# Deformable convolution: bilinear tents made on eight places per axis one unit ahead, stored and reloaded, and spread over 64 places by matmul

**Profiler page.** One profiled execution on the slowest core, in us unless ns is written; L12 is line 12 of the kernel. 1 busy time (PEld: TensorE's weight loads), 2 busy tenths in 40 slices (PEclk: granted clock), 3 DMA queues, 4 the chain that ended last, 5 costly groups with the idle time before them and its releaser, 6 DMA issues.

```text
span 7440.8 us, 166757 instructions
## 1 busy us (share of the span) xinstructions
PE 5410.2 (73%) x58678; PEld 3068.4 (41%) x58679; DVE 4855.7 (65%) x7384; ACT 3470.7 (47%) x5499; POOL 2356.1 (32%) x2465
## 2 busy tenths in 40 slices
PE   3488888876688888882568888886588888888200
PEld 3355555543344444441445555554244444444100
DVE  5247676766788888884417766766678888887221
ACT  1256666642455555551146666663255555554001
POOL 0137777774000000000017777777100000000430
PEclk9799999986899999996789999996799999999555
DMA  3434444422100000001534433431200000001227
GB/s 132 132 96 101 100 101 100 101 57 80 38 14 14 15 15 15 14 16 49 146 103 101 101 96 98 101 94 32 97 13 14 14 14 14 15 15 52 79 72 222
DMA packets 622753, 499.23 MB, mean 67 GB/s; under 512 B 409120, under 2 KB 532000, under 8 KB 604576
## 3 DMA queue, kind: packets, MB, share of 16 engines
q1 hardware_dynamic: 552480, 420.86, 20.0%
q0 software_dynamic: 70144, 76.69, 4.7%
HBM read 337.27 MB, written 134.81 MB: 63 GB/s over the span
## 4 chain that ended last, share of the span: by engine, by line
PE 30%; POOL 16%; issue 14%; DVE 12%; DVEq 8%; DMA 8%; ACT 6%; SPq 4%; PEldq 1%; ACTq 1%; POOLq 0%; PEld 0%
POOL work L510 14%; PE ps L1357 9%; PE ps L1411 5%; PE ps L1289 4%; DVEq L1030 3%; SPq L435 2%; ACT work L715 2%; PE ps L1384 2%; POOL abuf L549 2%; PE ps L1242 2%; PE ps L1394 2%; PE ps L1209 2%; DMA work<-x 1%; DVE work L951 1%; DVE work L945 1%
## 5 line engine op out<-in xcount | busy, mean ns | idle before, releaser
L510 POOL DMA_INDIRECT work<-kv_table,idx_st x2048 | 2047.2, 1000 | 924.8 <-issue 648.8
L715 ACT ACTIVATE work<-ps 128x1024 f32<-128x1024 f32 x1152 | 1187.1, 1030 | 1222.4 <-PE ps L1411 1135.3
L1289 PE MATMUL ps<-work,bbuf 128*128 128x256 f32 x4096 | 1121.7, 401 | 279.2 <-ACT work L633 271.3
L530 POOL COPY small<-bbuf 128x512 f32 (+1 forms) x256 | 157.0, 614 | 2913.8 <-PE ps L1384 2753.0
L1029 DVE TENSOR_SCALAR work<-work 128x1024 f32<-128x1024 f32 x1152 | 795.5, 691 | 313.2 <-ACT work L715 313.2
L1289 PEld LDWEIGHTS ps<-work,bbuf 128*128 128x128 f32 x4096 | 716.7, 194 | 526.3 <-issue 441.9
L1411 PE MATMUL ps<-chan,sel 128*64 128x256 bf16 x9216 | 742.8, 284 | 251.1 <-DMA chan<-bbuf 126.3
L640 ACT ACTIVATE bbuf<-ps 128x512 f32<-128x512 f32 x1024 | 612.8, 599 | 543.1 <-PE ps L1289 480.2
L1033 DVE TENSOR_TENSOR abuf<-work 128x512 f32<-128x512 f32 x1152 | 798.4, 693 | 90.8 <-issue 9.4
L1411 PEld LDWEIGHTS ps<-chan,sel 128*64 128x64 bf16 x9216 | 422.6, 111 | 1038.3 <-ACT work L715 761.8
L1357 PE MATMUL ps<-bbuf,wgt 128*128 (+1 forms) x1152 | 700.3, 693 | 38.3 <-DVEq L265 38.3
(11 more groups left out here) (180 smaller groups left out, 7327.8 us busy)
## 6 DMA issues: line engine op xcount, KB each, us to landing
bbuf<-rows_dram SPq DMA_DIRECT2D x128, 1024.0 KB
kv_table<-work SPq DMA_DIRECT2D x32, 1024.0 KB, 4.4
bbuf<-wpos_dram SPq DMA_DIRECT2D x256, 128.0 KB
work<-kv_table,idx_st POOLq DMA_INDIRECT x2048
chan<-bbuf SPq DMA_DIRECT2D x768, 32.0 KB, 1.8
y_dram<-y_sb SPq DMA_DIRECT2D x65, 256.0 KB, 2.0
abuf<-x SPq DMA_DIRECT2D x8, 2048.0 KB, 13.9
rows_dram<-bbuf SPq DMA_DIRECT2D x32, 512.0 KB, 6.6
```

The lines of the kernel that those rows point to most:

```text
L510: pool.indirect_dma_start(gat[:, u, s, :], None, kv_entries, bass.IndirectOffsetOnAxis(ap=idx_st[:, u, s:s + 1], axis=0))\
L715: act.activation(far[:, j % 2], ps[:, 2 + j % 2 * 2:4 + j % 2 * 2, :].rearrange("p a s -> p (a s)"), ACT.Abs).then_inc(far_ready, 1)
L1289: last = pe.matmul(ps[:, 5 + q % 2, f * UC:(f + 1) * UC], arow[:, v, (2 * q + f) * W:(2 * q + f + 1) * W], hat[:, v, 1, :], start=True, st ...
```

**Timings so far.**

- time, median of 3 runs: 7436.79 us (7436.06 to 7438.73)
- the profiled execution: 7442.56 us, its span 7440.8 us
- busy: PE, DVE, ACT, POOL: 73%, 65%, 47%, 32% of the span
- 2500 to 3300 us (first convolution stage), busy: PE, DVE, ACT, POOL: 693.4, 649.6, 421.2, 41.7 us of 800
- granted TensorE clock there: 0.96 to 0.97
- one unit (from its first distance matmuls to the next unit's): 2610.75 to 2655.99, 45.2 us

**Computes.**

```python
off = conv3x3(x, w_off) + b_off                # 27 channels: 18 offsets, 9 masks
dy, dx, mask = offsets of 9 taps, sigmoid(last 9)
py = hh - PAD + ky + dy;  px = ww - PAD + kx + dx
# v00..v11: the four pixels around (py, px), 0 outside the image
val = v00*(1-wy)*(1-wx) + v01*(1-wy)*wx + v10*wy*(1-wx) + v11*wy*wx
val = val * mask[:, None]
out = jnp.einsum('bckhw,ock->bohw', val, w.reshape(CHO, CHI, K*K)) + b
# then batch norm over the batch, gamma, beta, relu, and the residual
```

**Modification.** The tent of a tap in one axis depends on the place in that axis alone, so it is now made for 8 places per axis and not for 64. For the unit after the present one, in three pieces (8 + 8 + 2 of the 18 rows of taps and axes), TensorE makes the distances, ScalarE takes `Abs` and `Relu(1 - .)`, VectorE multiplies one axis by the mask, and the tents are split in three bf16 parts: ScalarE copies the first and second part, GpSimd does the two subtractions. Each piece goes to DRAM and comes back in another layout (`hats`). In the 18 steps TensorE spreads these over the 64 places with a matrix of ones, ScalarE copies the y half (512 columns) to SBUF, and VectorE multiplies it by the x half straight from PSUM (512 columns). The mask spreading and its ScalarE copies are gone, and the values are copied out of PSUM by VectorE and ScalarE, half each. The offsets are made and split two units ahead, the split in four portions between steps 11 and 14. `hat2` lies over weights of the attention, which are loaded again for g = 1. GpSimd's copies of image tiles now stand among its subtractions, in program order.

```diff
+STEPS = [[(j // 4, j % 4 * 2 + m) if j < 16 else (j % 2 * 2 + m, K2 - 1) for m in range(2)] for j in range(ND)]
+PIECE_END = (8, 16, ND)
...
+        hat2 = wgt[:, 0:2 * UN]
+        hparts = [b.bitcast(BF16).rearrange("p (r k) -> p r k", r=3)
+                  for b in (work[:, 4608:6144], sb("hparts", [P, 3 * UN])[:, :])]
...
+                def channels(n, first=False):
+                    if not first:
+                        sp.wait_ge(mask_mm, n * 3)
+                        sp.sem_inc(sp_turn, 1)
...
+                def store_hats(m, v, i, first=False):
+                    r = (v + i) % 2
+                    sp.wait_ge(part2, m * 3 + (i + 1))
+                    sp.sem_inc(sp_turn, 1)
+                    if not first:
+                        sp.wait_ge(hats_loaded[i], m * 48)
+                    if i < 2:
+                        sp.dma_start(hats_dram[i].rearrange("r p k -> p r k"), hparts[r]).then_inc(hats_stored[r], 16)
+                    else:
+                        sp.dma_start(last_dram.rearrange("r p k -> p r k"), hparts[r][0:2 * C, :, 0:UN])\
+                          .then_inc(hats_stored[r], 16)
+                def load_hats(m, v, i, first=False):
+                    sp.wait_ge(hats_stored[(v + i) % 2], (m - v) * 24 + ((3 * v + i) // 2 * 16 + 16))
+                    sp.sem_inc(sp_turn, 1)
+                    if not first:
+                        sp.wait_ge(d_mm, (m - 1) * ND + PIECE_END[i])
+                        sp.sem_inc(sp_turn, 1)
+                    for part in range(3):
+                        to = hats[part * C:(part + 1) * C]
+                        if i < 2:
+                            sp.dma_start(to[:, i * 8:i * 8 + 8].rearrange("p (q a) s -> p q (a s)", a=2),
+                                         hats_dram[i, part].rearrange("(q p) k -> p q k", q=4)).then_inc(hats_loaded[i], 16)
+                        else:
+                            sp.dma_start(to[:, 16:18], last_dram[part].rearrange("(q p) s -> p q s", q=2))\
+                              .then_inc(hats_loaded[i], 16)
...
+                def unit(n, i, u, first=False, more=True, hats_next=True):
+                    if hats_next:
+                        for k in range(2):
+                            store_hats(n + 1, 1 - u, k)
+                            if k and more:
+                                channels(n + 2)
+                            load_hats(n + 1, 1 - u, k)
+                        store_hats(n + 1, 1 - u, 2)
+                    if not first:
+                        store_y(n - 1, i - 1, 1 - u)
+                    if hats_next:
+                        load_hats(n + 1, 1 - u, 2)
...
-                def tiles_of(n, i, first=False):
-                    for s in range(4):
-                        if s >= 2 or not first:
-                            pool.wait_ge(pat_mm, n * 4 + (s - 1))
-                        at = pad[:, bass.ds(i * TS, PS), 8 * TS * s:8 * TS * s + PS]
-                        pool.tensor_copy(tiles[:, s % 2, :].rearrange("p (t r c) -> p t r c", r=PS, c=PS),
-                                         bass.AP(at.tensor, at.offset, [list(at.ap[0]), [TS, 8], [PADW, PS], [1, PS]]))\
-                            .then_inc(tiles_ready, 1)
-                tiles_of(g * NU, 0, first=True)
-                with pool.Fori(1, NU) as i:
-                    tiles_of(i + g * NU, i)
+                def tile_of(n, i, s, first=False):
+                    if not first:
+                        pool.wait_ge(pat_mm, n * 4 + (s - 1))
+                    at = pad[:, bass.ds(i * TS, PS), 8 * TS * s:8 * TS * s + PS]
+                    pool.tensor_copy(tiles[:, s % 2, :].rearrange("p (t r c) -> p t r c", r=PS, c=PS),
+                                     bass.AP(at.tensor, at.offset, [list(at.ap[0]), [TS, 8], [PADW, PS], [1, PS]]))\
+                        .then_inc(tiles_ready, 1)
+                def rest_of(m, v, i):
+                    rows, cols = (P, 2 * UN) if i < 2 else (2 * C, UN)
+                    pool.wait_ge(part0, m * 3 + (i + 1))
+                    pool.tensor_tensor(hat2[0:rows, 0:cols], hat2[0:rows, 0:cols], hparts[(v + i) % 2][0:rows, 0, 0:cols],
+                                       ALU.subtract).then_inc(rest0, 1)
+                def third_of(m, v, i):
+                    rows, cols = (P, 2 * UN) if i < 2 else (2 * C, UN)
+                    pool.wait_ge(part1, m * 3 + (i + 1))
+                    part = hparts[(v + i) % 2]
+                    pool.tensor_tensor(part[0:rows, 2, 0:cols], hat2[0:rows, 0:cols], part[0:rows, 1, 0:cols],
+                                       ALU.subtract).then_inc(part2, 1)
+                def unit(n, i, u, more=True):
+                    for s in range(2):
+                        if more:
+                            (rest_of, third_of)[s](n + 1, 1 - u, 0)
+                        tile_of(n, i, 2 + s)
+                    if more:
+                        rest_of(n + 1, 1 - u, 1)
+                        third_of(n + 1, 1 - u, 1)
+                        for s in range(2):
+                            tile_of(n + 1, i + 1, s)
+                        rest_of(n + 1, 1 - u, 2)
+                        third_of(n + 1, 1 - u, 2)
...
+                def distances(m, i):
+                    act.wait_ge(place_mm, m * 3 + (i + 1))
+                    if not isinstance(m, int) or m or i:
+                        act.wait_ge(part2, m * 3 + i)
+                    rows, cols = rows_of(i)
+                    act.activation(hat2[rows, 0:cols], ps[rows, 6 + i // 2:8, :].rearrange("p a s -> p (a s)"), ACT.Abs)\
+                       .then_inc(place_ev, 1)
+                def hats_of(m, i):
+                    rows, cols = rows_of(i)
+                    act.drain()
+                    act.activation(hat2[rows, 0:cols], hat2[rows, 0:cols], ACT.Relu, bias=1.0, scale=-1.0).then_inc(hat_ready, 1)
+                def part_of(m, v, i, k):
+                    rows, cols = rows_of(i)
+                    if k == 0:
+                        act.wait_ge(hat_masked, m * 3 + (i + 1))
+                        if not isinstance(m, int) or m * 3 + i >= 2:
+                            act.wait_ge(hats_stored[(v + i) % 2], (m - v) * 24 + (3 * v + i) // 2 * 16)
+                    else:
+                        act.wait_ge(rest0, m * 3 + (i + 1))
+                    act.activation(hparts[(v + i) % 2][rows, k, 0:cols], hat2[rows, 0:cols], ACT.Copy)\
+                       .then_inc((part0, part1)[k], 1)
...
+                    m, v = n + 1, 1 - u
                     for j in range(ND):
                         act.wait_ge(d_mm, n * ND + (j + 1))
-                        if j or not first:
+                        if j >= 2 or not first:
                             act.wait_ge(samp_ready, n * ND + (j - 1))
-                        act.activation(far[:, j % 2], ps[:, 2 + j % 2 * 2:4 + j % 2 * 2, :].rearrange("p a s -> p (a s)"),
-                                       ACT.Abs).then_inc(far_ready, 1)
-                        if 4 <= j < 4 + K2:
-                            act.wait_ge(mask_mm, n * K2 + (j - 3))
-                            if j == 4:
-                                act.wait_ge(val_ev, n * len(PAIRS))
-                            act.activation(mskb[:, j - 4, :], ps[:, 6 + j % 2, :], ACT.Copy).then_inc(mask_ev, 1)
-                        if j == K2 + 1 and not last:
-                            offsets(n + 1)
+                        act.activation(yhat[:, j % 2], ps[:, 3 + j % 2 * 2, :], ACT.Copy).then_inc(yhat_ev, 1)
+                        if hats_next:
+                            if j in (0, 8, 15):
+                                distances(m, j // 7)
+                            if j in (1, 9, 16):
+                                hats_of(m, j // 7)
+                            if j in (3, 11, 17):
+                                part_of(m, v, j // 8, 0)
+                            if j in (6, 14):
+                                part_of(m, v, j // 8, 1)
+                        if j == 10 and more:
+                            offsets(n + 2)
+                    act.wait_ge(conv_mm, n)
+                    for t, (q0, q1) in enumerate(PAIRS):
+                        act.wait_ge(val_mm, n * len(PAIRS) + (t + 1))
+                        act.activation(columns_of(vals, q0, q1, 1), ps[:, VB[t % 3][1], 0:(q1 - q0) * K2 * PP]
+                                       .rearrange("p (q k s) -> p q k s", k=K2, s=PP), ACT.Copy).then_inc(val_act, 1)
+                        if t == 1 and hats_next:
+                            part_of(m, v, 2, 1)
...
+                def mask_hats(m, i):
+                    rows = slice(0, P if i < 2 else C)
+                    dve.wait_ge(hat_ready, m * 3 + (i + 1))
+                    dve.wait_ge(mask_mm, m * 3 + (i + 1))
+                    dve.tensor_tensor(hat2[rows, 0:UN], hat2[rows, 0:UN], ps[rows, 6, :], ALU.mult).then_inc(hat_masked, 1)
+                def sampled_at(j):
```

(209 more changed lines are left out.)

127 lines of the change are left out of this document (70 added, 57 removed).

**After the run.** Change in run time: +6.7%.

The changed kernel takes 7936.2 us (median of 4 runs, 7928.9 to 7937.0) against 7436.4 us: a ratio of 1.0671 (95% interval 1.0652 to 1.0689). It is 500 us slower.

The account below looks back on a forecast made before the run. TensorE was taken to bound the convolution units; about +1.5 us a unit times 62 (+93 us) plus +40 us for the first units gave +133, shaded to +110: 7545 us, range 7390 to 7650.

Parts of the forecast that it names:

- The gain at the end of a unit: End of each convolution unit: offsets two units ahead and copies shared by two engines save about 5.2 us.
- The tiles behind the subtractions: Start of a unit: TensorE idles 3.8 to 5.1 us for the fourth tile, 0.6 to 1.7 for the third; 5.5 summed.
- Steps 9 to 17: Forecast for steps 10 to 14: VectorE's split and mask take about 2 us a step, costing some 1 us; 1.2 summed.
- The beginning of a stage: First unit of each group: making its tents serially costs about 20 us, +40 us in all.
- The sum and its shading: Whole kernel: +93 us from the units and +40 from the first units give +133, shaded to +110.
- The three terms of a unit: Each convolution unit: -5.2 + 5.5 + 1.2 = about +1.5 us, times 62 is +93 us.

**Why the prediction was right in its direction and wrong in its size.**

The main cause of the 500 us is the order of GpSimd's program. The copies of the third and fourth image tile stand behind the first piece's two subtractions, whose inputs come late, and TensorE waits for them in every unit. Moving each of those copies ahead of the subtraction in front of it, and nothing else, took off 470 us (7936.2 to 7465.6). The second cause is that VectorE's split of the offsets runs beside GpSimd's subtractions of the second piece: with those cut to 32 of 1024 columns, and most of their result left out, the kernel took 7613.1 us, 323 us less. With both it took 7193.5 us, 243 us under the kernel before. The forecast of 7545 us, 110 above the kernel before, had the first cause in its sum, and it lacked the second.

**The gain at the end of a unit: right.** Forecast -5.2 us, because the offsets are ready two units ahead and two engines copy the values. Measured: the next unit starts 4.6 us after the values (the products of patches and samples) began and not 9.9, so -5.3.

**The tiles behind the subtractions: right in the mechanism, a little short.** Forecast, 5.5 us in the sum, were 3.8 to 5.1 us of idle TensorE at step 6 and 0.6 to 1.7 at step 5. The waits were 4.39 and 0.63. GpSimd's two-input pass of 1024 columns took 2.12 us, within the bounds of 1.2 to 2.5 drawn from its copy of 512. The Trainium skill ("GPSIMD Engine Reference", 3.1, Elementwise) has 4497 ns for a two-input addition of 2048 columns. The trace agrees nearly: half of that is 2.25 us, and half the columns took 2.12. What the term lacked is the clock. After 4.39 us without work TensorE was granted 0.52 of its speed for the next 2.9 us, near the lower of its two levels (1.2 GHz), and four transposes took 1.12 us for 0.66, an offset tap 1.91 for 1.15. So the unit reached step 9 after 24.7 us and not 18.6: +6.1, and the kernel with the copies ahead had it after 18.4. In every second unit the slow stretch was 5.7 us long and step 9 came after 26.0.

**Steps 9 to 17: the step that failed.** The prediction gave VectorE's split and mask about 2 us a step in steps 10 to 14, with no word of GpSimd's subtractions beside them, and charged 1.2 us. From step 9 to the values a unit took 16.8 us before and 22.7 after, 23.4 in every second one: +5.9 to +6.6 and not +1.2. Two things were missing. First, the instructions do not keep their durations beside GpSimd: the subtraction took 2.58 us for 0.69 and the cast 1.51 for 0.43, 3 us more in the chain that releases TensorE's next step. The Trainium skill states it ("SBUF — State Buffer", Who interferes with whom): "A DVE instruction with two SBUF inputs contends with a GpSimd instruction that reads SBUF". By the same section of the Trainium skill a cast can contend as well, where it runs in a mode that takes two ports, and the instruction that comes second waits until the first is over. The trace agrees: the subtraction began 0.1 us after GpSimd's 2.12 us instruction and ended 0.55 us after its end, the cast ended 0.27 us after the end of GpSimd's, and products whose one input is in PSUM kept 0.69 us beside GpSimd. With short GpSimd subtractions and the split in the same place they took 682 and 416 ns, and from step 9 to the values it was 17.7 us: +0.9, about what was forecast. Second, the clock again: TensorE waited 2.25 and 1.09 us at steps 16 and 17, the granted clock was 0.62 over the next 8 us, and the last ten passes of the convolution taps took 7.04 us where the kernel before had 4.56 (6.32 in the units between, behind waits of 2.25 and 0.65 us). In the kernel before, a clock of 0.65 in the second half of the values cost nothing, because the next unit started 9.9 us after the values began with it (3.48 us of work) and without it (2.54). Where the slow stretch came later, at the start of the next unit (0.66 from 2656 to 2660 us), that unit took 46.7 us and not 45.2.

**The beginning of a stage: right in kind, too small.** Forecast were 20 us in each of the two stages, for making the first unit's tents with nothing beside them; measured 50. The tents delay the first step by 21 us (1918.7 to 1939.7), as estimated, but then the first unit's next piece waits for the second unit's channels, whose twelve small DMAs stand behind all hat transfers in the same queue: 21.7 us without TensorE work.

**The sum and its shading.** The three terms of a unit were forecast at +1.5 us. Measured were -5.3 + 6.1 + 5.9 = +6.7 in the unit looked at and 6.4 in the mean of 31 units. Over the 62 units of both stages that is 394 us, and with 100 us for the two beginnings 494. The forecast of 7545 us was 391 us short, of which about 300 us are the unit terms, most of it steps 9 to 17, 60 the beginnings, and 23 the shading of the sum from +133 to +110, for which no reason was given.

**What was not the cause.** From 2800 to 3200 us no wait of TensorE for a DMA appears, though the core moves 80 GB/s there and not 14. The longer handover from TensorE over ScalarE to VectorE in each step did not cost the time either: with the tile copies ahead TensorE was busy for all 17.92 us of steps 0 to 8. And putting VectorE's split back after the last step, as in the kernel before but two units ahead, saved only 64 us, and nothing clear on top of the tile copies. From step 9 to the values it then took 15.9 us, but the split stands in front of the copies of the values, and the next unit starts 9.2 us after they began, so most of the gain of 5.3 us at the end of a unit is lost again.

**What to carry to other kernels.**

When work is given to an engine that already serves the critical one, put the old, short service ahead of the new work in its program, and ask for each instruction what it will be queued behind; two copies of 0.6 us a unit cost 470 us here because each stood one line too low. When moving elementwise work to GpSimd, price not its own duration but those of VectorE's instructions beside it that read two operands from SBUF or cast: here the two that ran beside one of 2.1 to 2.4 us ended only after it. And charge a new wait of TensorE on the path with more than its length, since the matmuls behind it can run at the lower clock.

**What was not expected of the hardware.**

The length of a wait does not tell how long TensorE is slow behind it. Behind the same wait of 4.39 us the granted clock was 0.52 for 2.9 us in one unit and 0.51 for 5.7 us in the unit before. Behind two waits of 2.25 and 1.09 us that were 1 us apart it was 0.62 for 8 us. And behind a wait of 1.27 us it was 0.72 over the last taps in four of 17 units of the kernel with the tiles first and short subtractions, which had no wait over 1.3 us there. In the kernel with short subtractions alone, which waits 4.39 us earlier in each unit, it was 1.00 behind the same wait of 1.28 us. Why was not tried. GpSimd's subtraction on 64 partitions and 512 columns took 1.15 us, that on 128 partitions and 1024 columns 2.12 us, and that on 32 columns 0.25 to 0.46 us.
